# Attention with an 8-bit feed-forward branch: dividing the attention values without turning them

## What was changed

The side jobs `turn_values` and `turn_heads` are gone. DVE takes the reciprocal of the whole copied block, 128 x 512, in a new step `invert_sums`; one DMA on SP's queue reads the eight rows of it that hold reciprocals of sums and writes each of them to 16 rows of `factor`; GpSimd multiplies the copied block by `factor` (`scale_heads`). The output product then contracts the block as it lies, in two halves of 128 rows, with Wo's rows put in the same padded order (zeros elsewhere), so it has two matmuls where it had one. The bias that goes through Wo is handled in the same two halves.

```diff
-EVEN = {1: ("turn_heads", -2), 2: ("out", -2), 3: ("k0", 4), 4: ("turn_maxima", 1), 5: ("turn_values", -1),
-        6: ("k1", 4)}
+EVEN = {2: ("out", -2), 3: ("k0", 4), 4: ("turn_maxima", 1), 6: ("k1", 4)}
...
-        inverse = sbuf("inverse", [P, 32], F32)
-        heads = sbuf("heads", [P, SEQ], F32)
-        headsT = sbuf("headsT", [P, SEQ], F32)
+        inverse = sbuf("inverse", [P, 2 * SEQ], F32)
+        factor = sbuf("factor", [P, 2 * SEQ], F32)
+        headsT = sbuf("headsT", [P, 2 * SEQ], F32)
...
+            def load_factor(it, k):
+                if exists(it, k):
+                    sp.wait_ge(sums_inverted, batch(it, k) + 1)
+                    pass_wait(sp, sp_passed)
+                    if due(count := batch(it, k)):
+                        sp.wait_ge(heads_ready, count)
+                        pass_wait(sp, sp_passed)
+                    src = inverse[HEAD:P:16, :].rearrange("r (one w) -> r one w", one=1)
+                    sp.dma_start(factor[:], src.to_broadcast([8, 16, 2 * SEQ]))\
+                      .then_inc(factor_loaded, 16)
...
                     load_stacks(it, k + 2)
                     load_stacks(it, k + 3)
+                    load_factor(it, k - 1)
...
                     store_result(it, k - 2)
+                    load_factor(it, k)
...
+            def scale_heads(it, k):
+                if exists(it, k):
+                    pool.wait_ge(factor_loaded, (batch(it, k) + 1) * 16)
+                    pool.wait_ge(values_copied, batch(it, k) + 1)
+                    if due(count := side("out", it, k - 1)):
+                        pool.wait_ge(side_written, count)
+                    g.tensor_tensor(headsT[:], valuesT[:], factor[:], ALU.mult).then_inc(heads_ready, 1)
...
                     quantise(it, k - 1)
+                    scale_heads(it, k - 1)
...
-                if name == "turn_values":
-                    groups = ps_side[:].rearrange("p (h c) -> p h c", c=16)
-                    v.reciprocal(inverse[:], groups[:, :, 8]).then_inc(sums_inverted, 1)
...
-                    ins = v.tensor_tensor(heads[:].rearrange("p (h d) -> p h d", d=HEAD), groups[:, :, 0:HEAD],
-                                          factor, ALU.mult)
...
+            def invert_sums(it, k):
+                if exists(it, k):
+                    dve.wait_ge(values_copied, batch(it, k) + 1)
+                    if due(count := batch(it, k)):
+                        dve.wait_ge(factor_loaded, count * 16)
+                    v.reciprocal(inverse[:], valuesT[:]).then_inc(sums_inverted, 1)
...
                     side_job(it, k, s)
+                    if s == 2:
+                        invert_sums(it, k - 1)
...
-                    pe.wait_ge(side_read, side("turn_heads", it, j))
+                    pe.wait_ge(heads_ready, batch(it, j) + 1)
                     pe.wait_ge(x8_ready, batch(it, j) + 1)
                     for half in range(2):
-                        mm(ps_side[:, half * P:(half + 1) * P], headsT[:, half * P:(half + 1) * P], woT[:],
-                           start=True, stop=True)
+                        for g in range(2):
+                            mm(ps_side[:, half * P:(half + 1) * P],
+                               headsT[:, g * SEQ + half * P:g * SEQ + (half + 1) * P], woT[:, g, :], start=g == 0,
+                               stop=g == 1)
```

More of the change, by code:

```diff
@@ L35 @@
 T_COLS = T_FLAG + 1
-EVEN = {1: ("turn_heads", -2), 2: ("out", -2), 3: ("k0", 4), 4: ("turn_maxima", 1), 5: ("turn_values", -1),
-        6: ("k1", 4)}
-ODD = {0: ("v0", 1), 1: ("turn_heads", -2), 2: ("out", -2), 3: ("v1", 1), 4: ("turn_maxima", 1),
-       5: ("turn_values", -1), 6: ("q0", 5), 7: ("q1", 5)}
+EVEN = {2: ("out", -2), 3: ("k0", 4), 4: ("turn_maxima", 1), 6: ("k1", 4)}
+ODD = {0: ("v0", 1), 2: ("out", -2), 3: ("v1", 1), 4: ("turn_maxima", 1), 6: ("q0", 5), 7: ("q1", 5)}
 TURNS = {(-4, 6): 1, (-4, 7): 2, (-3, 0): 3, (-3, 1): 4, (-3, 2): 5, (-3, 4): 6, (-3, 6): 7, (-2, 3): 8, (-2, 4): 9,
@@ L158, in attention_and_ffn @@
         raw = sbuf("raw", [P, 5, P], F32)
-        wo_order = sbuf("wo_order", [P, P], F32)
+        wo_order = sbuf("wo_order", [P, 2, P], F32)
         wqT = sbuf("wqT", [P, P], F32)
@@ L162, in attention_and_ffn @@
         wvT = sbuf("wvT", [P, P], F32)
-        woT = sbuf("woT", [P, P], F32)
+        woT = sbuf("woT", [P, 2, P], F32)
         w8 = sbuf("w8", [P, P], BF16)
         w8T = sbuf("w8T", [P, P], BF16)
-        bias_rows = sbuf("bias_rows", [3, 4, P], F32)
-        bias_cols = sbuf("bias_cols", [P, 3, 3], F32)
+        bias_rows = sbuf("bias_rows", [3, 5, P], F32)
+        bias_cols = sbuf("bias_cols", [P, 4, 3], F32)
         bo_rows = sbuf("bo_rows", [P, P], F32)
@@ L239, in attention_and_ffn @@
         weights_turned = sem("weights_turned")
+        pads_cleared = sem("pads_cleared")
         wo_reordered = sem("wo_reordered")
@@ L286, in attention_and_ffn @@
         sums_inverted = sem("sums_inverted")
+        factor_loaded = sem("factor_loaded")
+        heads_ready = sem("heads_ready")
         x8_scaled_ready = sem("x8_scaled_ready")
@@ L460, in body @@
                     store_result(it, k - 2)
+                    load_factor(it, k)
             rounds(sp, body)
-            for k in (-3, -2, -1):
+            store_result(ROUNDS, -3)
+            load_factor(ROUNDS, -1)
+            for k in (-2, -1):
                 store_result(ROUNDS, k)
@@ L471, in _ @@
             g = nc.gpsimd
+            g.memset(bias_rows[:, 3:5, :], 0.0).then_inc(pads_cleared, 1)
+            g.memset(wo_order[:], 0.0).then_inc(pads_cleared, 1)
             g.memset(fill[:, 0, :], 0.0)
@@ L612, in body @@
                     quantise(it, k - 1)
+                    scale_heads(it, k - 1)
             rounds(pool, body)
-            quantise(ROUNDS, -1)
             finish(ROUNDS, -2)
             add_bias(ROUNDS, -1)
+            quantise(ROUNDS, -1)
+            scale_heads(ROUNDS, -1)
             finish(ROUNDS, -1)
@@ L677, in side_job @@
                 j = k + ahead
-                if name not in ("q0", "q1", "k0", "k1", "v0", "v1", "turn_maxima", "turn_heads") or not exists(it, j):
+                if name not in ("q0", "q1", "k0", "k1", "v0", "v1", "turn_maxima") or not exists(it, j):
                     return
@@ L691, in side_job @@
                     ins = nc.scalar.copy(max_rows[:, j % 2, :], ps_side16[0:HEADS, 0:SEQ])
[L692 to L696, removed]
                 else:
@@ L711, in copy_values @@
                     act.wait_ge(values_summed, batch(it, k) * QUADS + QUADS)
-                    if due(count := side("turn_values", it, k - 1)):
-                        act.wait_ge(side_written, count)
+                    if due(count := batch(it, k)):
+                        act.wait_ge(heads_ready, count)
                     nc.scalar.copy(valuesT[:], ps_values[:]).then_inc(values_copied, 1)
@@ L735, in act_batch @@
                         act.wait_ge(wo_turned, 1)
-                        nc.scalar.copy(woT[:], ps_rows[1][:, 0, 0, 0:P]).then_inc(weights_ready, 1)
+                        nc.scalar.copy(woT[:].rearrange("p g d -> p (g d)"), ps_rows[1][:, 0, 0, :])\
+                          .then_inc(weights_ready, 1)
             def body(it):
@@ L806, in reorder @@
                 for g in range(2):
-                    to = dst[:, 64 * g:64 * g + 64].rearrange("p (j e d) -> p j e d", e=2, j=4)
+                    to = dst[:, g, :].rearrange("p (j e c) -> p j e c", e=2, j=4)[:, :, :, 0:HEAD]
                     ins = v.tensor_copy(to, src[:, 64 * g:64 * g + 64].rearrange("p (e j d) -> p j e d", e=2, j=4))
@@ L813, in _ @@
             dve.wait_ge(biases_loaded, 48)
-            reorder(bias_rows[:, 3, :], bias_rows[:, 0, :])
+            dve.wait_ge(pads_cleared, 2)
+            reorder(bias_rows[:, 3:5, :], bias_rows[:, 0, :])
             for b in range(2):
@@ L824, in _ @@
             dve.wait_ge(biases_turned, 1)
-            v.tensor_copy(bias_cols[:], ps_rows[0][:, 0, 0, 0:9].rearrange("p (a b) -> p a b", a=3))\
+            v.tensor_copy(bias_cols[:], ps_rows[0][:, 0, 0, 0:12].rearrange("p (a b) -> p a b", a=4))\
              .then_inc(bias_cols_ready, 1)
@@ L832, in _ @@
             dve.wait_ge(late_weights_loaded, 32)
-            reorder(wo_order[:], raw[:, 3, :]).then_inc(wo_reordered, 1)
+            reorder(wo_order, raw[:, 3, :]).then_inc(wo_reordered, 1)
             v.tensor_reduce(amax_w, raw[:, 4, :], AX.X, ALU.max, apply_absolute_value=True).then_inc(weight_largest, 1)
@@ L908, in side_job @@
                 j = k + ahead
-                if name not in ("turn_values", "out", "weight8", "largest_w", "largest_x") or not exists(it, j):
+                if name not in ("out", "weight8", "largest_w", "largest_x") or not exists(it, j):
                     return
                 dve.wait_ge(side_written, side(name, it, j))
-                if name == "turn_values":
```

(25 more changed lines are left out.)

## The computation

```python
xn = layernorm(x)
q, k, v = rope(xn @ Wq.T + bq), rope(xn @ Wk.T + bk), xn @ Wv.T + bv     # 16 heads of 8 columns
attn = softmax(q @ k.T / sqrt(8))                                         # 256 x 256 for each head
vals = (attn @ v) with the heads side by side
out = x + (vals @ Wo.T + bo) + bf16(fp8(xn) @ fp8(Wf).T * scales + bf)
```

## Baseline

| | |
|---|---|
| median of 3 runs | 482.72 us (482.67 to 482.97) |
| the profiled execution's own time | 482.88 us |
| its span in the profile | 481.1 us |
| PE busy | 425.7 us, 88% of the span |
| DVE busy | 402.8 us, 84% |
| ACT busy | 368.9 us, 77% |
| POOL busy | 317.2 us, 66% |

### Profiler output for the unedited kernel

The page is one execution under the profiler, slowest core; times in us unless marked ns, Lnnn a source line. Parts: engine busy times, 40 slices in busy tenths (PEclk is TensorE's granted clock), DMA queues, the critical chain, the costliest instruction groups (busy, mean ns, idle before and its releaser), DMA issues.

```text
span 481.1 us, 15187 instructions
## 1 busy us (share of the span) xinstructions
PE 425.7 (88%) x5006; PEld 175.7 (37%) x5006; DVE 402.8 (84%) x633; ACT 368.9 (77%) x813; POOL 317.2 (66%) x419
## 2 busy tenths in 40 slices
PE   3578769999999999999999999999999999999982
PEld 1234324343433333333434333433333343333331
DVE  5878969988898889998898889888989989899412
ACT  3876558888788888887788788787888888888870
POOL 5799728777667666766677777766776767632333
PEclk9996569999999999999999999999999999999996
DMA  7950232414141413223141404151414133220000
GB/s 212 277 157 2 66 89 67 146 34 139 41 155 48 152 46 124 74 80 117 55 131 66 131 33 131 44 153 44 152 46 140 61 98 103 64 84 13 13 12 22
DMA packets 69178, 43.61 MB, mean 91 GB/s; under 512 B 3731, under 2 KB 65686, under 8 KB 69142
## 3 DMA queue, kind: packets, MB, share of 16 engines
q1 hardware_dynamic: 68614, 42.88, 29.0%
q10 hardware_dynamic: 528, 0.26, 0.2%
HBM read 21.89 MB, written 17.30 MB: 81 GB/s over the span
## 4 chain that ended last, share of the span: by engine, by line
PE 52%; ACT 10%; issue 10%; DVE 9%; POOL 6%; DMA 2%; SPq 1%; ACTq 1%; DVEq 1%; POOLq 0%
PE ps_values L1089 17%; PE ps_cols L1058 15%; ACT probs L672 9%; PE ps_side L1114 5%; DVE maxima L904 4%; PE ps_side L1154 4%; PE ps_side L1119 4%; PE ps_side L1131 3%; PE ps_side L1148 2%; DVE inverse L914 2%; DMA k_stack<-scratch_k 2%; DVE heads L920 1%; POOL rotated L531 1%; POOL turned L525 1%; DVE x_scaled L951 1%
## 5 line engine op out<-in xcount | busy, mean ns | idle before, releaser
L904 DVE TENSOR_REDUCE maxima<-ps_rows 128x4 f16<-128x1024 f32 x256 | 308.4, 1226 | 30.6 <-PE ps_rows L1032 27.3
L672 ACT ACTIVATE probs<-ps_cols 128x512 f32<-128x512 f32 x512 | 278.4, 600 | 52.0 <-PE ps_cols L1058 49.5
L1089 PE MATMUL ps_values<-probs,v_pad 128*32 128x256 f32 x2048 | 164.9, 394 | 4.3 <-ACT valuesT L715 1.3
L1058 PE MATMUL ps_cols<-q_stack,k_stack 32*128 32x256 f16 x1024 | 137.1, 275 | 18.2 <-ACT probs L672 5.3
L1032 PE MATMUL ps_rows<-k_stack,q_stack 32*128 32x256 f16 x1024 | 136.3, 281 | 1.7 <-DVE maxima L904 1.7
L1058 PEld LDWEIGHTS ps_cols<-q_stack,k_stack 32*128 32x128 f16 x1024 | 42.0, 92 | 107.4 <-ACT probs L672 63.8
L578 POOL TENSOR_SCALAR x_magic<-x_magic 128x256 f32<-128x256 f32 x32 | 12.9, 405 | 99.8 <-DVE x_magic L954 50.6
L1089 PEld LDWEIGHTS ps_values<-probs,v_pad 128*32 128x32 f32 x2048 | 41.3, 108 | 60.8 <-issue 60.0
L525 POOL TENSOR_TENSOR turned<-turned,table 128x512 f32<-128x512 f32 x32 | 40.7, 1273 | 6.2 <-ACT turned L686 5.8
L686 ACT ACTIVATE turned<-ps_side,bias_cols 128x256 f32<-128x256 f32 x64 | 30.2, 472 | 18.1 <-PE ps_side L1114 17.2
L1032 PEld LDWEIGHTS ps_rows<-k_stack,q_stack 32*128 32x128 f16 x1024 | 40.7, 93 | 5.2 <-DVE maxima L904 3.4
(11 more groups left out here) (106 smaller groups left out, 445.4 us busy)
## 6 DMA issues: line engine op xcount, KB each, us to landing
q_stack<-scratch_q SPq DMA_DIRECT2D x32, 256.0 KB, 3.5
k_stack<-scratch_k SPq DMA_DIRECT2D x32, 256.0 KB, 3.8
scratch_q<-parts SPq DMA_DIRECT2D x16, 256.0 KB, 2.4
scratch_k<-parts SPq DMA_DIRECT2D x16, 256.0 KB, 2.5
out<-result SPq DMA_DIRECT2D x32, 128.0 KB, 1.8
xc<-xnT SPq DMA_DIRECT2D x14, 256.0 KB, 2.3
scratch_q<-parts SPq DMA_DIRECT2D x16, 128.0 KB, 2.1
scratch_k<-parts SPq DMA_DIRECT2D x16, 128.0 KB, 2.1
```

The source lines that it names most:

```text
L672: nc.scalar.activation(probs[:, h % 8, :], ps_cols[:, h % 2, :], ACT.Exp, scale=SCALE)\
L904: v.tensor_reduce(to, ps_rows[u % 2][:], AX.X, ALU.max, negate=True).then_inc(rows_reduced, 1)
L1058: ins = mm(ps_cols[:, j, kt * SEQ:(kt + 1) * SEQ], k_stack[rows, buf, t, kt * P:(kt + 1) * P], q_stack[rows, buf, t, :], start=True, stop= ...
L1089: ins = mm(ps_values[32 * j:32 * j + 32, g * SEQ:(g + 1) * SEQ], v_pad[:, buf, kt, h, :], probs[:, h % 8, kt * SEQ:(kt + 1) * SEQ], start= ...
```

## A guess before measuring

DVE was to become the limit: 11.8 - 0.77 + 3.3 = 14.3 us per batch, plus 0.6 idle, 1.9 more than now; 32 batches give 61 us, the end 4 to 6 more. Predicted 550 us, 528 to 585.

## Measured

Change in run time: +35.5%.

The changed kernel takes 653.57 us (653.18 to 656.96), the kernel before 482.85 us in the same comparison: ratio 1.3545, 95% interval 1.3495 to 1.3594, so it is 170.7 us slower. The profile's span is 650.9 us. Two lines of its page follow, the busy times of the engines and the granted clock of PE in 40 slices, in tenths of full speed. DVE works 481.9 us, 79 us more, and is idle for a larger share of the time than before (74% busy, it was 84%).

The account below looks back on a forecast made before the run.

Parts of the forecast that it names:

- The reciprocal costs about 6.1 ns a column, 3.3 us for 512: DVE's new reciprocal of 128 x 512: a straight line from 1, 16 and 32 columns, estimated at about 3.3 us.
- The rival: On DVE, a 512-column reciprocal streams like other operations, about 0.6 us; time then about 473 us; faster had chance 0.04.
- PE can use the reciprocal to finish the two slots that the buffers allow, so I leave 0.6 us of idle: 14.9 us a batch: Steady rounds: DVE works 14.3 us per batch plus 0.6 idle, 1.9 us more than now; 32 batches give 61 us.
- 1.9 us a batch: Steady rounds: growth of a batch to 14.9 us with DVE as the limit; 61 us over 32 batches.
- The batch of 13.0 us: Steady rounds before the change: a 26 us stretch read as two batches, about 13.0 us each.
- The DMA was counted only at the end of the kernel, as about 2 us: End of the kernel: a DMA of about 2 us in the longer chain, within 4 to 6 us more.
- PE's 0.3 us and ACT's copy of 0.4 us saved in each batch: Per batch, PE does some 0.3 us less and ACT loses a 0.4 us copy; both on the shared path.
- GpSimd's 1.27 us a batch off the path, and 4 to 6 us more at the end: GpSimd gets 1.3 us on 9.3 of 13 per batch, off the path; the longer end chain adds 4 to 6.

## Afterwards

### Why the direction was right and the size far too small

The kernel became 170.7 us slower (653.57 against 482.85 us in one comparison) where 67 us were forecast. The main cause is the reciprocal over the whole block of 512 columns: with it cut to 32 columns the kernel took 524.16 us, so it accounts for 129.4 us. The second cause is the DMA that spreads the factors: with that taken out as well the kernel took 482.85 us, another 41.3 us. With both gone nothing of the loss is left.

- **The reciprocal costs about 6.1 ns a column, 3.3 us for 512: right.** It took 3342 ns. The estimate came from three reciprocals of the kernel before, of 1, 16 and 32 columns at 158, 253 and 348 ns; a run with pieces of 128 columns showed 935 ns, on the same line. The rival, that a wide reciprocal streams like other DVE work, is refuted: it takes 6.2 ns a column ((3342 - 343) / 480) against 1.2 ns for the maxima (1220 ns for 1024 columns). The Trainium skill (VectorE: DVE Perf Modes, "First, the fixed hardware budget") says that the reciprocal is an iterative division with a repeat count of 8. That section gives no time for it; the 6.2 against 1.2 ns fit a repeated operation, and no run here shows the count.

- **"PE can use the reciprocal to finish the two slots that the buffers allow, so I leave 0.6 us of idle: 14.9 us a batch": this step failed.** It took DVE's work as the limit, with DVE's idle time falling from 1.2 to 0.6 us a batch, and gave 1.9 us a batch. The added work was sized right: DVE's busy time grew by 79.1 us (402.8 to 481.9), 2.5 us a batch as forecast. The idle time was not: DVE stood idle for 78.3 us of the span before and for 169.0 us after, 90.7 us more, where the forecast had some 19 us less (0.6 us in each of 32 batches). The two make the 169.8 us by which the span grew. In the steady part DVE was busy 151.36 of 200 us, so about 4.4 us of the 17.95 us of a batch were idle. PE did not finish two slots. In each of the 28 reciprocals that start between 98 and 592 us it scored the rows of one; in the batch at 336 us the other buffer was already full when the reciprocal began. PE then stands for up to 2.8 us, until the reciprocal is over and one more reduction of 1.2 us has freed a buffer, and these stops add up to 79.1 us. PE, which was busy for 24.83 of 26 us before, has little room to make them up, and its clock falls behind them. So DVE, once free, waits for PE in turn: its idle time ahead of the maxima rose from 30.6 to 104.8 us. With the DMA out, the length of the reciprocal costs 125.5 us, 3.9 us for each of 32 batches: 93.1 us more work of DVE and 31.2 us more idle time. An unread reciprocal of this size put into the kernel before cost 110.4 us, about its own 107.0, so DVE's idle time absorbs nothing there either.

- **The batch of 13.0 us was read too long.** The stretch of 26 us was taken for two batches. From the first to the last reciprocal a batch took 12.52 us before and 17.95 after. This moves the level of the sum, 14.9 us a batch, and not the 1.9 us that it adds.

- **PE's clock was left out.** Before, the granted clock in the steady part was 1.00 (2.4 GHz). In the changed kernel it was 0.50 (1.2 GHz) in the 7 us behind one of the stops. With the DMA out, the wide reciprocal made the same matmuls 52.1 us longer in busy time. With the stops filled with unneeded matmuls, in a kernel whose factor DMA was issued behind the other loads, the clock in a 100 us stretch rose from 0.80 to 1.00, DVE's idle time over the span fell from 133.1 to 112.3 us, and the time from 616.26 to 597.68 us. So about 18.6 us at least of that kernel's loss are the clock's; for the changed kernel itself this was not measured. The clock's share is a part of what the two causes cost, not a third beside them.

- **The DMA was counted only at the end of the kernel, as about 2 us: this step failed too.** It moves 256 KB in each batch and is issued by the queue that also issues the loads for PE's next projections and the small shift transfers. SP waits for the reciprocal before it issues it, and what stands behind it in SP's program waits as well. The load of the next columns took 4.8 us instead of 2.3 from issue to landing, and PE waited 23.2 us for it. Taking the DMA out gave 45.2 us beside the wide reciprocal and 41.3 us beside the short one. With the DMA only moved behind the loads, the wide kernel gained 37.3 us and the load landed after 2.3 us again; the kernel with the short reciprocal gained 6.3 us by the same move, since PE then waited 24.6 us for the shift transfers behind the DMA. The Trainium skill (DMA: Bandwidth & Descriptors, "Queues, rings and completion order") says that each DMA engine consumes the descriptors of a ring in order; the landing time of 4.8 us behind the DMA and of 2.3 us ahead of it agrees. Which part of the 41 to 45 us is SP's waiting and which is shared bandwidth was not separated.

- **PE's 0.3 us and ACT's copy of 0.4 us saved in each batch: they did not show.** With the short reciprocal and no DMA, all else of the change in place, the kernel took 482.85 us, the time of before (ratio 0.9991, 0.9958 to 1.0025), though PE was busy 2.2 us less, DVE 14.5 us less and ACT 8.8 us less over the span. DVE's idle time ahead of its step behind the output product rose from 22.2 to 46.3 us there, and that product has eight passes where it had four; so the longer product may be what holds the batch, which was not tried.

- **GpSimd's 1.27 us a batch off the path, and 4 to 6 us more at the end: right.** The same kernel, with GpSimd's product in it, ran in the old time. From the last reciprocal to the end it was 9.7 us and became 15.9 us, 6.2 us more.

### What to carry to other kernels

When work is added to an engine that is 90% busy and is coupled by few buffers to another at 95%, do not let the idle time that is left absorb any of it. Count what the other engine can still do when the longest piece begins, with the buffers as full as they are then. The rest is a stop of that engine, and the idle time of the first grew here as the other came out of its stop at a lower clock. A DMA that waited for a computation held up what its queue issued after it here; before adding one, look for what stands behind it and who waits for that. Cost an operation from several sizes of it in the trace, above all when a change makes it 16 times as wide.

### What the runs showed of the hardware

The reciprocal on DVE follows a straight line in its columns at these sizes: 158 ns for 1, 253 for 16, 343 to 352 for 32, 935 for 128 and 3342 for 512, with no difference between a PSUM source and an SBUF source beyond 9 ns at 32 columns. Single ones of 4 and 12 columns in the opening of the kernels scatter about it, from 139 to 366 ns. Filling PE's stop with 12 unneeded matmuls in each of 31 batches made the kernel with the factor DMA behind the loads 18.6 us faster, at a granted clock of 0.955 over the span where it was 0.798. The shift transfers, of 2 KB each, took 3.67 us in many batches, and 4.43 us in one, on the chain of waits when they were issued behind the 256 KB factor DMA, and PE waited 132.0 us for them in the kernel with the reciprocal in pieces, which issues that DMA later.
